# A perceiver block: the self attention's work in another order

### What is the reference?

```python
x = x + cross_attention(layernorm(x), ctx, lens)       # x: 4 x 128 x 512, ctx: 4 x 2048 x 512
x = x + self_attention(layernorm(x))
x = x + feed_forward(layernorm(x))                     # quantised weights and activations, 512 -> 1536 -> 512
...
def self_attention(x, w_qkv, b_qkv, w_out, b_out):     # 16 heads of 64
    qkv = jnp.einsum('bsd,dthe->bsthe', x, w_qkv) + b_qkv
    q, k, v = (qkv[:, :, 0], qkv[:, :, 1], qkv[:, :, 2])
    scores = jnp.einsum('bqhe,bkhe->bhqk', q, k) / jnp.sqrt(jnp.float32(head_dim))
    scores = scores - 1000000000.0 * (1.0 - causal)
    weights = jax.nn.softmax(scores, axis=-1)
    answers = jnp.einsum('bhqk,bkhe->bqhe', weights, v)
    return jnp.einsum('bqhe,hed->bqd', answers, w_out) + b_out
```

### What was edited?

The output projection of batch 2 joins those of batches 0 and 1 in the drain of the cross attention (`OUT_FIRST`), and the self attention sums it from PSUM bank 2 at its start. In the self attention the scores of batch 0 come ahead of, and those of batch 1 between, the second query and key projections, and the products with P all come behind them; the values of batch 1 move behind them too. Until the last of these projections the ring uses four banks in place of two. Eleven buffers hold turned P in place of three, and four hold turned outputs in place of two. The wait for the turned rows of batches 0 and 1 at the end of the cross attention is dropped, and stands at their next users instead; three tiles share memory with others. The engines' orders follow. The row of the value bias is converted in two parts and later in the stage.

```diff
-OUT_FIRST, NORM_AT = (262, 266), (266, 270)
+OUT_FIRST, NORM_AT = (262, 266, 270), (266, 270)
...
         with ExitStack() as attn:
+            row_parts = [sb(f"row_parts{i}", [P, 2, D], F16, attn) for i in range(2)]
...
-        w_parts = [sb(f"ffn_parts{i}", [P, 2, D], F16, c) for i in range(2)]
+        w_parts = g["row_parts"]
...
             for i in range(2):
                 sp.wait_ge(w_kept_done[i], 16 * PIECES // 2)
-                sp.wait_ge(xt_in[i], 16)
...
-                for b in range(2):
+                for b in range(len(OUT_FIRST)):
...
-        HALF = 2 * P
+        HALF, TURNED = 2 * P, 11
         NORMS = [("out", 2), ("out", 3)] + [("again", b) for b in range(B)]
-        RING = ([("qk", 0, i) for i in range(2)] + [("out", 2)] + [("qk", 0, i) for i in range(2, 7)] + [("out", 3)]
-                + [("qk", 0, i) for i in range(7, 16)] + [("v", b, n) for b in range(2) for n in range(2)]
-                + [("qk", 1, i) for i in range(13)] + [("again", 0)] + [("qk", 1, i) for i in range(13, 16)]
-                + [("v", b, n) for b in range(2, 4) for n in range(2)] + [("again", b) for b in range(1, 4)])
+        RING = ([("qk", 0, i) for i in range(7)] + [("out", 3)] + [("qk", 0, i) for i in range(7, 16)]
+                + [("v", 0, n) for n in range(2)] + [("qk", 1, i) for i in range(16)]
+                + [("v", b, n) for b in range(1, 4) for n in range(2)] + [("again", b) for b in range(4)])
...
+        EARLY = at["qk", 1, 15] + 1
+        RING_BANKS = [(6, 7, 0, 1)[n % 4] if n < EARLY else 6 + n % 2 for n in range(len(RING))]
+        bank_free = [max([m + 1 for m in range(n) if RING_BANKS[m] == RING_BANKS[n]], default=0) for n in range(len(RING))]
...
-        pt = [sb(f"att_pt{i}", [P, 8, P], F16, c) for i in range(3)]
+        pt = [sb(f"att_pt{i}", [P, 8, P], F16, c) for i in range(TURNED)]
...
-        ots = [ot[:, i, :, :, :] for i in range(2)]
+        ots = [ot[:, i, :, :, :] for i in range(B)]
...
-        xn_parts = [sb(f"att_xn_parts{i}", [P, 2, D], F16, c) for i in range(2)]
+        xn_parts = g["row_parts"]
...
-            return bank[6 + at[key] % 2]
+            return bank[RING_BANKS[at[key]]]
...
-                wait(sp, pv_done, n - 2)
-                sp.dma_start_transpose(pt[n % 3][:, :, :], p_parts[n % 3][:, :, :].rearrange("p a n -> p (a n)")).then_inc(
+                wait(sp, pv_done, n - TURNED + 1)
+                sp.dma_start_transpose(pt[n % TURNED][:, :, :], p_parts[n % 3][:, :, :].rearrange("p a n -> p (a n)")).then_inc(
...
-            for n in range(6):
+            for n in range(8):
                 p_turned(n)
+            sp.wait_ge(ring_done, at["qk", 1, 15] + 1)
             o_turned(0)
-            p_turned(6)
-            o_turned(1)
-            p_turned(7)
-            o_turned(2)
-            o_turned(3)
-            for n in range(8, 12):
+            for n in range(8, 16):
                 p_turned(n)
-                if n == 8:
-                    sp.wait_ge(ring_done, at["qk", 1, 15] + 1)
-                weights_turned(range(4 * (n - 8), 4 * (n - 7)))
-            p_turned(12)
-            p_turned(13)
-            o_turned(4)
-            p_turned(14)
-            p_turned(15)
-            o_turned(5)
+                weights_turned(range(2 * n - 16, 2 * n - 14))
+                if n in (9, 10, 12, 14, 15):
+                    o_turned((9, 10, 12, 14, 15).index(n) + 1)
             o_turned(6)
...
             def scored(b):
                 pe.wait_ge(ring_free, at["qk", b // 2, 15] + 1)
+                if b == 0:
+                    pe.wait_ge(agg, 1)
                 s = slice(b * P, (b + 1) * P)
...
-                    pe.wait_ge(ring_free, at["v", b, j // 2] + 1)
+                    pe.wait_ge(ring_free, max(EARLY, at["v", b, j // 2] + 1))
...
             for i in range(16):
-                if i == 2:
-                    out(2)
                 if i == 7:
                     out(3)
                 queries_keys(0, i)
-            for b in range(2):
-                values(b, 0)
-                values(b, 1)
-                scored(b)
+            values(0, 0)
+            scored(0)
+            values(0, 1)
             for i in range(16):
-                if i in (2, 5, 9, 12):
-                    n = 2 * (2, 5, 9, 12).index(i)
-                    valued(n)
-                    valued(n + 1)
-                if i == 13:
-                    again(0)
+                if i == 8:
+                    scored(1)
                 queries_keys(1, i)
+            values(1, 0)
+            valued(0)
+            valued(1)
             scored(2)
+            values(1, 1)
+            valued(2)
+            valued(3)
             values(2, 0)
+            valued(4)
+            valued(5)
             values(2, 1)
             scored(3)
+            valued(6)
+            valued(7)
+            values(3, 0)
             valued(8)
             valued(9)
-            values(3, 0)
             values(3, 1)
             valued(10)
             valued(11)
+            again(0)
+            valued(12)
+            valued(13)
             again(1)
-            for n in range(12, 16):
-                valued(n)
+            valued(14)
+            valued(15)
             rows_turned(0)
             again(2)
             rows_turned(1)
...
                 act.wait_ge(xn_done, m + 1)
+                act.wait_ge(xt_in[m], 16)
...
             high_v(0, 0)
+            powers(0)
             high_v(0, 1)
-            powers(0)
             powers(1)
-            high_v(1, 0)
-            powers(2)
-            high_v(1, 1)
-            powers(3)
             for i in range(16):
                 high_qk(1, i)
-                if i in (1, 3, 5, 7):
-                    powers(4 + i // 2)
-                if i in (4, 7, 11, 14):
-                    o_high((4, 7, 11, 14).index(i))
+                if i in (1, 3, 9, 11, 13, 15):
+                    powers((1, 3, 9, 11, 13, 15).index(i) + 2)
+            high_v(1, 0)
+            o_high(0)
             powers(8)
+            high_v(1, 1)
             powers(9)
+            o_high(1)
+            powers(10)
             high_v(2, 0)
-            powers(10)
+            o_high(2)
+            powers(11)
             high_v(2, 1)
-            powers(11)
             powers(12)
+            o_high(3)
             powers(13)
-            o_high(4)
             high_v(3, 0)
...
+            nc.vector.scalar_tensor_tensor(resid[:, 2, :], bank[2][:, :], 1.0 / (V_UP * W2_UP), resid[:, 2, :], ALU.mult,
+                                           ALU.add).then_inc(r2_done, 1)
+            dve.wait_ge(r2_done, 1)
+            nc.vector.bn_stats(stats[:, 0, :], resid[:, 2, :]).then_inc(stat, 1)
+            dve.wait_ge(stat, 1)
+            nc.vector.bn_aggr(mean_var[:, 0, :], stats[:, 0, :]).then_inc(agg, 1)
...
             low_v(0, 0)
-            low_v(0, 1)
             maxed(0)
             maxed(1)
+            low_v(0, 1)
             maxed(2)
+            for i in range(16):
+                low_qk(1, i)
+                if i in (1, 8, 9, 11, 13):
+                    maxed(3 + (1, 8, 9, 11, 13).index(i))
             low_v(1, 0)
-            maxed(3)
-            low_v(1, 1)
-            maxed(4)
-            maxed(5)
-            for i in range(16):
-                if i == 13:
-                    summed(("again", 0))
-                low_qk(1, i)
-                if i in (1, 3):
-                    maxed(6 + i // 2)
-                if i in (3, 6, 10, 13):
-                    divided((3, 6, 10, 13).index(i))
+            divided(0)
             maxed(8)
             maxed(9)
+            low_v(1, 1)
+            divided(1)
             maxed(10)
             low_v(2, 0)
+            divided(2)
             maxed(11)
             low_v(2, 1)
             maxed(12)
             maxed(13)
+            divided(3)
             maxed(14)
+            low_v(3, 0)
             divided(4)
-            low_v(3, 0)
             maxed(15)
             low_v(3, 1)
             divided(5)
+            summed(("again", 0))
+            divided(6)
             normed(("again", 0))
             summed(("again", 1))
-            divided(6)
             divided(7)
             normed(("again", 1))
             summed(("again", 2))
```

More of the change, by code:

```diff
@@ L914, in self_attention @@
         p_parts = [sb(f"att_parts{i}", [P, 2, 4 * P], F16, c) for i in range(3)]
-        pt = [sb(f"att_pt{i}", [P, 8, P], F16, c) for i in range(3)]
+        pt = [sb(f"att_pt{i}", [P, 8, P], F16, c) for i in range(TURNED)]
         o_n = [sb(f"att_o_n{i}", [P, 8, HD], F32, c) for i in range(2)]
         o_parts = [sb(f"att_o_parts{i}", [P, 2, D], F16, c) for i in range(2)]
-        ots = [ot[:, i, :, :, :] for i in range(2)]
+        ots = [ot[:, i, :, :, :] for i in range(B)]
         xn = [sb(f"att_xn{i}", [P, D], F32, c) for i in range(2)]
-        xn_parts = [sb(f"att_xn_parts{i}", [P, 2, D], F16, c) for i in range(2)]
```

(82 more changed lines are left out.)

### What did one profiled run look like?

The page is one execution under the profiler, slowest core; times in us unless marked ns, Lnnn a source line. Parts: engine busy times, 40 slices in busy tenths (PEclk is TensorE's granted clock), DMA queues, the critical chain, the costliest instruction groups (busy, mean ns, idle before and its releaser), DMA issues. The chain is left out here.

```text
span 1252.1 us, 30958 instructions
## 1 busy us (share of the span) xinstructions
PE 1162.2 (93%) x11557; PEld 893.3 (71%) x11557; DVE 810.9 (65%) x1779; ACT 745.0 (60%) x1344; POOL 874.7 (70%) x749
## 2 busy tenths in 40 slices
PE   6899899999999999999999999999998798879958
PEld 4777677878788888888888788888875466434423
DVE  5777676687866678786667877666756344442772
ACT  5456666676676667676666776667665144512760
POOL 2689898888889898788888788889886232310510
PEclk9999999999999999999999999999999899979979
DMA  6769999999999999999999999999989343962000
GB/s 204 170 135 185 224 212 203 194 227 228 180 197 214 198 194 233 232 183 186 209 193 209 217 197 195 201 197 203 192 162 262 56 102 68 211 154 48 1 1 34
DMA packets 571062, 216.30 MB, mean 173 GB/s; under 512 B 507298, under 2 KB 538018, under 8 KB 570915
## 3 DMA queue, kind: packets, MB, share of 16 engines
q1 hardware_dynamic: 570914, 214.34, 84.9%
HBM read 68.37 MB, written 25.17 MB: 75 GB/s over the span
## 5 line engine op out<-in xcount | busy, mean ns | idle before, releaser
L142 PE MATMUL pair<-arena 128*128 128x256 f16 x2048 | 560.3, 274 | 20.4 <-DVE k_n L713 10.7
L143 PE MATMUL pair<-arena 128*128 128x256 f16 x2048 | 560.3, 274 | 0.0
L144 PE MATMUL pair<-arena 128*128 128x256 f16 x2048 | 560.2, 274 | 0.0
L497 POOL TENSOR_TENSOR p_parts<-probs,p_parts 128x512 f16<-128x512 f32 x256 | 306.0, 1201 | 26.5 <-ACT p_parts L609 26.2
L507 POOL TENSOR_TENSOR k_rinv<-k_ms,half_neg 128x8 f32<-128x8 f32 x128 | 227.3, 1776 | 103.7 <-DVE k_ms L707 103.5
L692 DVE CUSTOM_DVE_ANT_0 probs<-bank,mask 128x512 f32<-128x512 f32 x256 | 176.2, 688 | 177.7 <-PE bank L851 169.5
L142 PEld LDWEIGHTS pair<-arena 128*128 128x128 f16 x2048 | 200.7, 98 | 77.4 <-DVE k_n L713 17.0
L143 PEld LDWEIGHTS pair<-arena 128*128 128x128 f16 x2048 | 200.9, 98 | 48.0
L609 ACT ACTIVATE p_parts<-probs 128x512 f16<-128x512 f32 x256 | 161.0, 629 | 98.4 <-DMA pt<-p_parts 87.2
L144 PEld LDWEIGHTS pair<-arena 128*128 128x128 f16 x2048 | 201.1, 98 | 24.1
L581 ACT ACTIVATE probs<-probs,neg_max 128x512 f32<-128x512 f32 x256 | 183.0, 715 | 10.0 <-DVE neg_max L701 10.0
(11 more groups left out here) (243 smaller groups left out, 1871.6 us busy)
## 6 DMA issues: line engine op xcount, KB each, us to landing
raws<-in_ctx_t_dram SPq DMA_DIRECT2D x64, 256.0 KB, 3.6
side_kept<-side_parts SPq DMA_DIRECT2D x40, 256.0 KB, 3.5
arena<-side_kept SPq DMA_DIRECT2D x40, 256.0 KB, 5.0
w_kept<-ffn_turned SPq DMA_DIRECT2D x36, 256.0 KB, 3.4
side_raw<-in_w_qkv_dram SPq DMA_DIRECT2D x24, 256.0 KB, 3.4
arena<-w_kept SPq DMA_DIRECT2D x24, 256.0 KB, 4.4
q_kept<-ot SPq DMA_DIRECT2D x8, 512.0 KB, 3.7
q_now<-q_kept SPq DMA_DIRECT2D x31, 128.0 KB, 2.8
```

Of the source, the lines that this page charges most:

```text
L142: nc.tensor.matmul(to, x_hi[k], w_hi[k], start=(k == 0), stop=False)
L143: nc.tensor.matmul(to, x_hi[k], w_lo[k], start=False, stop=False)
L144: mm = nc.tensor.matmul(to, x_lo[k], w_hi[k], start=False, stop=(k == n - 1))
L497: nc.gpsimd.tensor_tensor(p_parts[n % PTS][:, 1, :], probs[n % PROBS][:, :], p_parts[n % PTS][:, 0, :], ALU.subtract).then_inc(p_lo_done, 1)
```

### What were the times without the change?

| | before |
|---|---|
| median of 3 runs | 1257.42 us (1251.2 to 1264.43) |
| profiled execution: its time, span | 1254.1 us, 1252.1 us |
| PE busy | 1162.2 us (93%) |
| POOL, DVE, ACT busy | 874.7, 810.9, 745.0 us |
| mean granted clock of TensorE | 0.982 |

### What was expected?

TensorE was taken to set the time in the self attention, so its idle time and work could be saved. 5.2 + 8 + 2.2 - 3.2 = 12.2 us, so 1245 us from 1257.4, range 1236 to 1254 us.

### What happened to the run time?

Change in run time: -1.3%.

| | before | after |
|---|---|---|
| median of 6 runs | 1251.88 us (1250.77 to 1264.43) | 1237.99 us (1232.09 to 1241.50) |
| profiled execution: its time, span | 1254.1, 1252.1 us | 1232.09, 1230.1 us |
| PE busy | 1162.2 us | 1156.2 us |
| mean granted clock | 0.982 | 0.988 |

The ratio of the times is 0.9867, 95% interval 0.9838 to 0.9897: the changed kernel is faster by 16.7 us (12.9 to 20.3, each what the ratio leaves of 1251.88 us). The two medians alone differ by 13.9 us, which also lies in that interval. The profiled execution of after was the fastest of its six, so the two spans differ by more, 22.0 us.

A forecast was written before the change was run, and what follows sets the result against it.

The forecast's parts named there:

- The moved projection: Batch 2's output projection, 24 matmuls, moves from the self attention into TensorE's 6.9 us idle time in the drain: 5.2 us saved.
- The idle time regained: Self attention, 1040 to 1100 us: new order and eleven buffers remove 8 of TensorE's 9.15 us idle time.
- The clock: From 1080 to 1100 us the granted clock was 0.89; a busy TensorE regains 0.11 of 20 us, 2.2 us.
- The new wait: Self attention: last scores wait for exponentials coming late in one burst, charged like the longest turned-P wait, 3.2 us.
- The way in which it was to end slower: Stage change delayed 5.2 us and ScalarE burst costing TensorE about 16 us: 1262 us; chance of over 1% slower 0.06.
- Two other explanations: Burst of weight loads made P late, spreading alone gains 8 us or more; deeper ring, two banks lose 10 us or more.

### Why was the prediction right in its mechanism and too small in its size?

The main cause of the measured gain is the new order of the self attention on TensorE. The whole change made the kernel 16.7 us faster (ratio 0.9867, 0.9838 to 0.9897), and with the order, its buffers, its banks and its spread weight loads kept but the projection of batch 2 put back it was still 15.1 us faster. In that run TensorE idled 4.16 us of the stage in place of 13.77, and its granted clock was 0.99 in place of 0.96.

The prediction said 1245 us, 12.4 us or just under 1% below a median of three runs, 1257.42 us, and gave equal chances to faster by over 1% and to within 1%. The result fell on the side of faster by over 1%, which it had not chosen. That 1237.99 us lie in its range of 1236 to 1254 us is partly luck: the base was measured again at 1251.88 us, and this lower base makes 5.5 of the 7.0 us between 1245 and 1237.99. The gain itself was summed to 12.2 us and measured 16.7. Part by part:

- **The moved projection, 5.2 us, free of cost in the drain's idle time: nearly right.** The drain grew by 1.1 us in the trace, so 4.1 us were left, and TensorE's idle time at the stage change fell from 6.9 to 4.5 us. Moved alone, the projection made the kernel 7.1 us faster (4.3 to 10.1); in that trace TensorE's busy time fell by 2.3 us more than the 5.2 us explain, about 2 us of it from the clock.
- **The idle time regained, 8 us: the right mechanism, a size too small.** About 10.3 us of waits went. The prediction looked at 1040 to 1100 us, where 9.15 us were idle, and a wait of 1.50 us for the division just ahead of that window went too. The reason given holds for the order: the waits for turned P (4.7 us) and for the divided output of the pair before (4.1 us) vanished. The transposes of the first eight P are issued from 1013.4 us on, most of them during the second projections, and the first product with P starts only at 1041.1 us; and by the code TensorE has scores, values or an output projection to do between any two pairs of products. That the buffers count by themselves did not hold: eight of them in the old order gave a ratio of 0.9989 (0.9968 to 1.0011). The new order needs them, since by its code it turns eight P before the first is used; they are no gain of their own.
- **The clock, 2.2 us: too small.** It was read from one window of 20 us, 0.11 of it. By windows of 2 us the whole stage lost 5.4 us to the lower clock before and 1.7 us after, so 3.7 us came back. The window of 20 us missed the part of the last slow stretch that lies behind 1100 us.
- **The new wait, minus 3.2 us: the step that failed.** TensorE was to wait for exponentials that come late in one burst, as long as the longest wait for turned P before. After the change it waits nowhere for an exponential or for P: between 1040 and 1080 us it is busy for 39.35 of 40 us. The one wait that came anew is another and half as long, 1.7 us ahead of the output projection of batch 2, which by the times of its DMA (issued at 1076.96 us and landed 4.0 us later, the first matmul at 1081.19) waits for the turned output. No row of the trace before showed the wait that was charged; it was a guess of a size.

So the prediction had TensorE's idle time in the stage fall by 8 - 3.2 = 4.8 us, and it fell by 8.4. With the sizes that the traces gave the sum is 5.2 - 1.1 + 8.4 + 3.7 = 16.2 us, beside 17.5 us by the traces of drain and stage and 16.7 us timed; 1.3 us of the traces' gain have no named cause.

The way in which it was to end slower, a stage change that comes 5.2 us later and a burst on ScalarE that TensorE waits for, did not come about: 1.1 us and none. Two other explanations were tried and fell. With the weight loads spread in the old order the time was the same (ratio 0.9996, 0.9978 to 1.0014), and with two ring banks in the changed kernel the whole gain stayed (0.9868, 0.9836 to 0.9901). The parts are not independent, though: with the burst of weight loads put back into the new order the trace's stage grew by 3.1 us, and TensorE waited 3.6 us for P again (timed, 2.9 us more, not clear of the noise). Which of the moves inside the new order saves how much was not tried apart. Nor were the dropped wait for the turned rows and the later conversion of the value bias; with both in place and the projection put back TensorE still stood idle for 7.4 us at the stage change, so the dropped wait is not seen to gain there, and in the trace before no wait of TensorE is named for the bias.

The Trainium skill, "TensorE: Matmul & The Clock Gate", section "HAM oscillation — how this bites in real kernels", tells of a kernel in which waits for a DMA let the clock gate fall back, so that each next group of matmuls starts slow and the cost is paid again. The trace before agrees for its longest wait for a DMA: behind the 3.19 us for turned P the granted clock was 0.50 in the row from 1090 us. Behind 1.92 us of waiting for VectorE's division it was 0.50 too, in the row from 1100 us. After the change, without such waits, it was 1.00 in every row from 1020 to 1080 us. Not every wait had this cost: those of 1.50 us near 1039 us before and of 1.68 us near 1080 us after left the clock at 1.00.

### What carries over to other kernels?

Where the engine that sets the time waits for a chain through four other engines, put work that needs nothing of it between the chain's start and its end; more buffers or a calmer DMA queue alone gave nothing here, where the old order used each result soon after it was made. Work that can move into an idle stretch ahead of a barrier was worth nearly its whole length here (4.1 of 5.2 us), since the barrier came only 1.1 us later. Count a removed wait together with the slow clock behind it, where the rows show one, over the whole stage and not over one window. Charge a new wait only by following the chain through the new order: the 3.2 us charged here never came, and 1.7 us came on a chain that the prediction did not name.

### What did the runs show of the hardware?

Idle time and the fall of the clock need not coincide. Before the change TensorE idled 6.94 us at the stage change, and the clock had fallen within the idle time, so that the next matmuls started slow (windows of 2 us, PE alone):

```profile
974.00:976.00 2.00, 0.00 (x0) 0.50 0.74 107
...
980.00:982.00 2.00, 2.00 (x12) 0.50 0.54 130
```

After the change it idled 4.54 us there, and the clock fell only once it worked again:

```profile
972.00:974.00 2.00, 0.41 (x2) 1.00 0.30 58
974.00:976.00 2.00, 0.00 (x0) 1.00 0.61 114
976.00:978.00 2.00, 1.05 (x9) 0.92 0.01 2
978.00:980.00 2.00, 2.00 (x11) 0.50 0.57 118
980.00:982.00 2.00, 2.00 (x16) 0.73 0.05 13
982.00:984.00 2.00, 2.00 (x21) 1.00 0.00 0
```

In this second trace the row from 974 holds no matmul and is at full clock; the row from 978 is full of matmuls at 1.2 GHz. So a shorter idle stretch did not spare the slow stretch: there was one behind 4.54 us, as before behind 6.94 us, and it cost about as much (1.7 and 1.9 us).
